# Reordering the weight-magnitude sums in attention, and the buffer bookkeeping of the down projection

**Profile.** One profiled execution on the slowest core, in us unless ns is written; L12 is line 12 of the kernel. 1 busy time (PEld: TensorE's weight loads), 2 busy tenths in 40 slices (PEclk: granted clock), 3 DMA queues, 4 the chain that ended last, 5 costly groups with the idle time before them and its releaser, 6 DMA issues.

```text
span 3059.1 us, 37963 instructions; the slowest of 8 cores (3030.9 to 3059.1 us)
## 1 busy us (share of the span) xinstructions
PE 2269.4 (74%) x14858; PEld 1453.4 (48%) x14858; DVE 1135.1 (37%) x1393; ACT 712.3 (23%) x1232; POOL 287.2 (9%) x453
## 2 busy tenths in 40 slices
PE   0299798898998988950799999587347992445883
PEld 0044353452443533510688888233225881334773
DVE  0043304224233143244111111535335765655444
ACT  0011122323323223233011111022232222341221
POOL 4100130110211211001010100000000000000000
PEclk9999899999999999975899999589557996677897
DMA  8700232433343333124474470074102432103322
GB/s 109 112 1 1 48 56 85 94 86 96 76 104 83 69 110 83 56 69 50 61 104 63 66 101 1 15 130 113 46 0 83 158 119 83 55 1 95 122 88 110
DMA packets 194597, 229.58 MB, mean 75 GB/s; under 512 B 15091, under 2 KB 162548, under 8 KB 193396
## 3 DMA queue, kind: packets, MB, share of 16 engines
q0 software_dynamic: 134160, 109.10, 22.1%
q1 hardware_dynamic: 59108, 109.66, 11.6%
q10 hardware_dynamic: 1152, 8.39, 0.7%
HBM read 294.23 MB, written 8.39 MB: 99 GB/s over the span
## 4 chain that ended last, share of the span: by engine, by line
PE 66%; DVE 15%; DMA 9%; issue 3%; ACT 3%; POOL 2%; DVEq 1%; ACTq 0%; POOLq 0%; SPq 0%
PE ps_all L765 15%; PE ps_all L482 7%; PE ps_all L462 7%; PE ps_all L1116 7%; PE ps_all L316 7%; PE ps_all L1311 6%; PE ps_all L531 4%; PE ps_all L526 3%; PE ps_all L977 3%; PE ps_all L549 2%; DVE wdb L1274 2%; DMA wfd<-wdnT 2%; DMA xTb<-xT 1%; DMA wqb<-wqT 1%; PE ps_all L421 1%
## 5 line engine op out<-in xcount | busy, mean ns | idle before, releaser
L765 PE MATMUL ps_all<-membuf,sigT 128*128 128x256 bf16 x4096 | 450.2, 274 | 47.1 <-DMA membuf<-mem 47.1
L765 PEld LDWEIGHTS ps_all<-membuf,sigT 128*128 128x128 bf16 x4096 | 402.2, 98 | 94.9 <-issue 47.1
L1311 PE MATMUL ps_all<-wdb,rtq 128*128 128x256 bf16 x2048 | 257.8, 294 | 92.1 <-DVE wdb L1274 53.6
L316 PE MATMUL ps_all<-xTb,wqb 128*128 128x512 bf16 x1024 | 222.8, 381 | 137.5 <-DMA wqb<-wqT 137.5
L1311 PEld LDWEIGHTS ps_all<-wdb,rtq 128*128 128x128 bf16 x2048 | 214.4, 105 | 135.4 <-issue 95.8
L1116 PE MATMUL ps_all<-wub,xqT 128*128 128x256 bf16 x2048 | 255.9, 292 | 23.0 <-DVE wub L1057 9.6
L1116 PEld LDWEIGHTS ps_all<-wub,xqT 128*128 128x128 bf16 x2048 | 211.7, 104 | 65.8 <-issue 29.5
L482 PE MATMUL ps_all<-vw,xTb 128*128 128x256 bf16 x2048 | 228.2, 275 | 12.4 <-DVE lsT L430 12.4
L462 PE MATMUL ps_all<-xTb,kw 128*128 128x512 bf16 x1024 | 223.9, 381 | 16.3 <-DMA kw<-wkT 16.3
L316 PEld LDWEIGHTS ps_all<-xTb,wqb 128*128 128x128 bf16 x1024 | 100.5, 98 | 259.2 <-issue 139.6
L482 PEld LDWEIGHTS ps_all<-vw,xTb 128*128 128x128 bf16 x2048 | 201.5, 99 | 43.0 <-issue 18.0
(11 more groups left out here) (160 smaller groups left out, 2056.2 us busy)
## 6 DMA issues: line engine op xcount, KB each, us to landing
swst<-wupT SPq DMA_DIRECT2D x64, 512.0 KB, 4.6
swst<-wdnT SPq DMA_DIRECT2D x64, 512.0 KB, 4.3
membuf<-mem POOLq DMA_DIRECT2D x64, 512.0 KB, 14.2
wfs<-wupT POOLq DMA_DIRECT2D x16, 1024.0 KB, 6.4
wfs<-wupT SPq DMA_DIRECT2D x16, 1024.0 KB, 6.0
wfd<-wdnT SPq DMA_DIRECT2D x16, 1024.0 KB, 7.0
wfd<-wdnT POOLq DMA_DIRECT2D x16, 1024.0 KB, 6.8
xTb<-xT POOLq DMA_DIRECT2D x64, 128.0 KB, 7.4
```

The source lines that it names most:

```text
L316: k.emit("tensor", lambda t, oc=oc, lc=lc, dc=dc, bank=bank: t.matmul(ps[bank][:, 0:CH], wqb[:, dc * D + oc * 128: dc * D + (oc + 1) * 128 ...
L765: k.emit("tensor", lambda t, ss=ss, m=m, dc=dc, bank=bank, buf=buf: t.matmul(ps[bank][:, 0:256], sigT[:, dc * OWN + ss * 128: dc * OWN + ( ...
L1311: k.emit("tensor", lambda t, ss=ss, ic=ic, bank=bank, buf=buf: t.matmul(ps[bank][:, 0:256], rtq[:, qbase(ss) + ic * 128: qbase(ss) + ic * ...
```

**Timings so far.**

| What | Value |
|---|---|
| Time, median of 2 | 3063.64 us (3062.86 to 3064.41) |
| Profiled execution: time / span of the slowest core | 3060.65 us / 3059.1 us |
| Spans of the 8 cores | 3030.9 to 3059.1 us |
| TensorE matmuls busy | 2269.4 us (74%) |
| VectorE busy | 1135.1 us (37%) |
| ScalarE busy | 712.3 us (23%) |
| The 128 sums (L302) | 152.9 us, 1215 ns each |
| TensorE idle before the down projection's matmuls (L1311) | 92.1 us |

**Computes.**

```python
# layer: x = LN(x + attn(x)); x = LN(x + ffn(x));  D = 2048, 16 heads, FFN width 4096
def attn(x):
    q, k, v = x @ w_q.T, x @ w_k.T, x @ w_v.T
    local   = causal_softmax(q, k) @ v                # 16 heads of 128
    mem_out = retrieve(elu(q) + 1, memories, norms)   # 4 memories of 2048 x 2048
    g = sigmoid(gate)
    return (g * mem_out + (1 - g) * local) @ w_o.T

def weight_quant(w):                                  # ternary weights
    s = clip(mean(abs(w)), EPS)
    return clip(round(w / s), -1, 1) * s

def ffn(h):
    h = act_quant(h) @ weight_quant(w_up).T
    h = square(relu(h))
    return act_quant(h) @ weight_quant(w_down).T
```

**Change tried.** The four sums that were emitted behind each attention group are emitted ahead of it. In the down projection, `dn_t[0]` is set right after the last matmul that reads buffer 0, and `dn_t[1]` right after the last one that reads buffer 1, instead of both after `flush_cells()`.

```diff
             for hip in range(2):
                 h = hp * 2 + hip
                 for o in range(2):
+                    for _ in range(4):
+                        if swq:
+                            emit_swjob2(swq.pop(0))
                     plist = pairs_by_o[o]
...
                         emit_group_fin(finq.pop(0))
                     att_t = tmm.n
                     gidx += 1
-                    for _ in range(4):
-                        if swq:
-                            emit_swjob2(swq.pop(0))
         while finq:
             emit_group_fin(finq.pop(0))
...
             emit_c4_mm(0, ss)
+            if ss == 7:
+                dn_t[0] = tmm.n
             if ss >= 1:
                 emit_c4_mm(1, ss - 1)
         emit_c4_mm(1, 7)
+        dn_t[1] = tmm.n
         flush_cells()
-        dn_t[0] = tmm.n
-        dn_t[1] = tmm.n
 
         adv_dn(12)
```

**Forecast.** TensorE was taken to set attention's pace except where in-order VectorE brings a closing late, with every engine waiting for VectorE at the phase's end. Sum: 3063.64 - 8.5 = 3055.1 us, predicted as 3055 us, range 3047 to 3062 us.

**Effect.** About level: a run takes 0.32% less time than it did.

The kernel with the change takes 3056.94 us (median of 29 runs) beside 3065.47 us for the kernel before (28 runs). The ratio is 0.9968, with a 95% interval of 0.9956 to 0.998: 6 to 13 us less. Runs in which the cores of one die had a lower clock are left out of every ratio here, so ratios and medians need not agree.

The account below looks back on a forecast made before the run.

Parts of the forecast that it names:

- one batch of sums: End of attention: four sums moved beside the last group's matmuls let the last reciprocal start 8.54 us earlier.
- the wait of 6.26 us at each third group: Third group's broadcast inside each head pair: VectorE's order is unchanged, so the wait stays in all eight pairs.
- The feared slowdown: Attention's head pairs: eight sums in a row beside w_k loads make a closing late once more per pair, 3105 us.
- the stated slow case: Attention: eight waits of 6.26 us on top of 3055 give 3105 us; slower by over 2% had chance 0.01.

**Why the prediction was right.**

**The gain is one batch of sums, taken from ahead of the last closing of attention.** The prediction was 3055 us, 8.5 us less than before; measured are 3056.94 against 3065.47 us, a ratio of 0.9968 (0.9956 to 0.998), and attention is 8.5 us shorter by the traces (976.7 after 985.2 us, means of 8 cores). The 2 us between 3055 and 3056.94 lie almost wholly in the starting point, which was 3063.64 us, the median of two runs. In these traces VectorE works through its list in order. Before, four sums, with two loads that they waited for, stood between the last two closings while TensorE had no matmuls left, 8.54 us from 1349.80 to 1358.34 us; the last group's matmuls, whose denominators the reciprocal reads, had ended at 1347.2 us. After the change the sums run beside the last group's matmuls, and TensorE waits 5.68 us for the last broadcast where it waited 14.22. With the sums moved in the last head pair alone the ratio was 0.9972 (0.9958 to 0.9987); with them moved in the seven other pairs alone attention took 985.8 us and the wait stayed at 14.49 us. With 16 sums in that place instead of 4, attention took 25.9 us more. (The 26 us worked out ahead for that were hit by luck: the sums cost 2 to 3 us more than reckoned, and a wait that the edit took away gave back as much more than its length.) The Trainium skill, page "PSUM — Partial Sum Buffer", section "Engine vs sequencer instructions", says that VectorE's queue is strictly first in, first out. By that rule sums placed ahead of a closing delay it whatever they wait for, and these traces agree: the last reciprocal follows the fourth sum in place of its own inputs.

**Nothing was won inside the head pairs, and the reason given holds.** The prediction said that VectorE's order there stays sums, closing, sums, closing, only with the sums of one group later, so that the wait of 6.26 us at each third group stays. It was 5.24 us after the change in the last pair, and 46.9 us over the eight pairs after 47.5 (means of 8 cores). That it is the batch between two closings that makes this wait, and not the shortness of the third group, was shown by taking all sums of a pair ahead of its first group: the wait was gone in all eight pairs and the ratio was 0.9795 (0.9753 to 0.9837).

**The second part of the change does nothing.** The prediction said that the ternary conversion stands behind the flush in VectorE's list, and that the flush waits for the last matmul anyway. With that part alone TensorE waited 19.83 us for the third tile's weights, after 19.87, the down projection spanned 428.3 us after 428.7, and the conversion started 0.18 us behind the flush in all three traces.

**The feared slowdown did not come.** Eight sums in a row beside the loads of w_k were to make a closing late in every pair, at 3105 us. No new waits appeared: TensorE waited before nine broadcasts, as before. In the second pair the eight sums were over at 563.8 us, and VectorE then stood 13.06 us until TensorE had ended the group that the next closing reads. With 16 sums in a row ahead of each pair's first group the mechanism did show up, in five pairs of the slowest core, with 10.4 us in all.

**What the prediction mis-sized without harm:** it priced a wait of TensorE by its length. The price is higher. With all 16 sums of the last pair put at its end, the wait at its third group went away; it had been 5.8 us long (mean of 8 cores) and gave back 8.8 us. Of the 3 us on top, 0.9 us are the broadcast behind it and 2.0 us the next group, whose first 6 us ran at half the clock with the broadcast. The last broadcast runs at half the clock before and after the change (2.04 us both times), so this did not enter the sum. By an estimate from these numbers the stated slow case would have been 3055 + 8 x 9.2 = 3129 us (9.2 = 6.26 + 0.9 + 2.0) and not 3105.

**What to carry to other kernels.**

When work is moved within the list of an engine, write down the order of the list before and after. A move by one loop turn leaves the steady state as it was and changes only the ends: here the whole gain of a change to 32 groups lies in the last one. A counter that is raised earlier frees nothing if the engine that reads it has by then waited for a later value for another reason. And what delays an engine is what stands ahead in its list: filler work belongs where a long stretch of the other engine covers all of it, loads included. Here that was worth more than the change itself: with all 16 sums of a pair ahead of its first group the ratio was 0.9795, where the change gave 0.9968.

**What the runs showed of the hardware.**

- A wait of 5 to 6 us costs TensorE more than its length. In the kernel before, the clock was 1.00 up to the wait, 0.50 in the 8 us behind it, and 1.00 again from 1335.4 us on; one wait of 6.26 us cost about 9.2 us (6.26, 0.9 on the broadcast and 2.0 on the next group). The Trainium skill, page "TensorE: Matmul & The Clock Gate", section "HAM oscillation — how this bites in real kernels", describes the same for waits on loads between bursts of matmuls: the engine is throttled in the gap and starts the next burst cold. This trace agrees, here for a wait on VectorE.
- The price of that is not the same each time. Behind the same gap of 1.77 us between the K and the V projection, the first 4 us ran at a clock of 1.00 in one pair and 0.57 in another pair of one execution, and the V projection took 28.11 or 29.77 us. It is so in the kernel before as well (1.00 and 0.67), in 2.5 of the seven later pairs of a core both before and after the change, and in 5.4 of them with all sums ahead of the pair's first group. No run here says what decides it.
- The same load of the first memory tile was waited for 40.3 us (mean of 8 cores) in one execution and 47.2 us in another with the same instructions. A difference of 7 us between single profiles was as large as the effect under study; the length of the changed phase on all cores was the steadier measure (985.2 us in the kernel before, 985.8 us with the down projection's part alone, and 985.8 us with the sums moved in the first seven pairs alone).
